# Attention fused with routed gates: the third batch finished from PSUM, and idle products in two gaps of TensorE

## The diff under test

`finish_most`, which took three tiles of batch 2 from PSUM to `attn`, multiplied them by the gates and added x, is gone. Each of the tiles 8 to 15 now gets one operation that multiplies PSUM, the inverse row sum and the gate, and x is added in three operations: for tiles 8 to 11, for 12 to 14 and for 15. Batch 2 is stored after one signal in place of two. TensorE gets a turn of eight idle products ahead of the scores of tile 5, and another between the last pair and the transposes of tile 7.

```diff
--- before.py
+++ after.py
@@ -287,7 +287,7 @@
             parts = [(b * TB, (b + 1) * TB) for b in range(B - 1)] + [(NT - TB, NT - 1), (NT - 1, NT)]
             for b in [0, 2, 1, 3, 4]:
                 first, end = parts[b]
-                sp.wait_ge(result_ready[b], {B - 2: 2, B - 1: TB - 1}.get(b, 1))
+                sp.wait_ge(result_ready[b], 1)
                 sp.dma_start(out_tiles[:, first:end, :], gate_tok[:, first:end, :]).then_inc(stored, 16)
             sp.wait_ge(stored, 16 * (B + 1))
 
@@ -763,20 +763,6 @@
                                 row_inv[:, tiles].unsqueeze(2).broadcast_to([P, TB, D]), ALU.mult
                                 ).then_inc(attn_ready, 1)
 
-            def finish_most(b):
-
-                first, end = b * TB, (b + 1) * TB - 1
-                tiles = slice(first, end)
-                dve.wait_ge(prob_ready, end)
-                link(v.reciprocal(row_inv[:, tiles], row_sum[:, tiles]))
-                dve.wait_ge(attn_psum, end)
-                link(v.tensor_tensor(attn[:, tiles, :], attn_bank[b % 2][:, 0:(TB - 1) * D].rearrange("p (i d) -> p i d", d=D),
-                                     row_inv[:, tiles].unsqueeze(2).broadcast_to([P, TB - 1, D]), ALU.mult))
-                dve.wait_ge(gates_loaded[b], 16)
-                link(v.tensor_tensor(gate_tok[:, tiles, :], attn[:, tiles, :], gate_tok[:, tiles, :], ALU.mult))
-                v.tensor_tensor(gate_tok[:, tiles, :], gate_tok[:, tiles, :], x[:, tiles, :], ALU.add
-                                ).then_inc(result_ready[b], 1)
-
             def attend(n, first, end):
                 if n < end:
                     mask_zeros(n)
@@ -784,8 +770,6 @@
                     find_max(n)
                 if n == NT - TB:
                     finish_attention(1)
-                if n == NT:
-                    finish_most(B - 2)
 
             square_xT(ON_PE - 1)
             for i in range(ON_PE * TB, NT):
@@ -862,25 +846,43 @@
                 attend(n, EARLY, NT)
 
 
-            dve.wait_ge(prob_ready, NT)
-            link(v.reciprocal(row_inv[:, NT - TB - 1:NT], row_sum[:, NT - TB - 1:NT]))
-            dve.wait_ge(gates_loaded[B - 1], 16)
+            third, last = (B - 2) * TB, (B - 1) * TB
+
+            def invert_sums(first, end):
+
+                dve.wait_ge(prob_ready, end)
+                link(v.reciprocal(row_inv[:, first:end], row_sum[:, first:end]))
 
             def multiply(n):
 
-                where = spare_attn_bank if n < NT - TB else last_attn_bank[n % TB]
-                dve.wait_ge(attn_psum, n + 1)
-                v.scalar_tensor_tensor(out=gate_tok[:, n, :], in0=where[:, 0:D], scalar=row_inv[:, n:n + 1],
+                b, q = divmod(n, TB)
+                if b == B - 1:
+                    where = last_attn_bank[q][:, 0:D]
+                elif q == TB - 1:
+                    where = spare_attn_bank[:, 0:D]
+                else:
+                    where = attn_bank[b % 2][:, q * D:(q + 1) * D]
+                dve.wait_ge(gates_loaded[b], 16)
+                dve.wait_ge(attn_psum, max(n, third + TB - 2) + 1)
+                v.scalar_tensor_tensor(out=gate_tok[:, n, :], in0=where, scalar=row_inv[:, n:n + 1],
                                        in1=gate_tok[:, n, :], op0=ALU.mult, op1=ALU.mult).then_inc(prod_ready, 1)
 
-            first = NT - TB - 1
-            multiply(first)
-            for n in range(first, NT):
-                if n + 1 < NT:
-                    multiply(n + 1)
-                dve.wait_ge(prod_ready, n - first + 1)
-                done = result_ready[B if n == NT - 1 else n // TB]
-                v.tensor_tensor(gate_tok[:, n, :], gate_tok[:, n, :], x[:, n, :], ALU.add).then_inc(done, 1)
+            def add_input(first, end, done):
+
+                dve.wait_ge(prod_ready, end - (B - 2) * TB)
+                v.tensor_tensor(gate_tok[:, first:end, :], gate_tok[:, first:end, :], x[:, first:end, :], ALU.add
+                                ).then_inc(done, 1)
+
+            invert_sums(third, NT - 2)
+            for n in range(third, last + 1):
+                multiply(n)
+            add_input(third, last, result_ready[B - 2])
+            multiply(NT - 3)
+            invert_sums(NT - 2, NT)
+            multiply(NT - 2)
+            add_input(last, NT - 1, result_ready[B - 1])
+            multiply(NT - 1)
+            add_input(NT - 1, NT, result_ready[B])
 
         @block.tensor
         def _(pe):
@@ -1039,6 +1041,9 @@
                 last.then_inc(attn_psum, 1)
 
             def attend(n):
+                if n == 5:
+                    pe.wait_ge(order_ready, 1)
+                    keep_busy(1, route_bank)
                 if n < EARLY:
                     scores(n)
                 if n == EARLY - 2:
@@ -1130,6 +1135,7 @@
             for n in range(EARLY + 1, EARLY + RING):
                 scores(n)
             pe.wait_ge(mixed_ready, PAIRS)
+            keep_busy(1, probT_bank[(EARLY + 1) % 2])
             for n in range(EARLY, NT + 1):
                 if n < NT:
                     transpose_prob(n)
```

## The program it belongs to

```python
xn = _layernorm(x, axis=-1)
# attention within each batch
scores = einsum(q, k) * SCALE
masked = jnp.where(jnp.tril(scores) == 0, -jnp.inf, scores)
s = einsum(softmax(masked), v)
# gates: each token goes to the nearest of 8 experts
h = rms_norm(xn) @ up_w[e]; a, g = split(h)
ffn = (a * silu(g)) @ down_w[e] + xn
x = x + s * _silu(ffn)
```

## Baseline

| what | us |
|---|---|
| median of 3 runs (lowest to highest) | 90.2 (89.65 to 90.68) |
| profiled execution, its own time | 89.97 |
| span of the profiled execution | 88.2 |
| last product of TensorE ends, in the span | 83.83 |
| last addition of VectorE ends, in the span | 85.20 |
| start to start of two L873 in a row | 0.26 |
| mean granted TensorE clock, as a share of full | 0.987 |
| busy shares PE, DVE, ACT, POOL | 88%, 74%, 55%, 60% |

### One profiled run, no edit

How to read it: one execution, slowest core, us unless ns; L and a number is a source line. 1 busy time by engine, 2 the same in 40 slices (tenths; PEclk the granted TensorE clock), 3 DMA queues, 4 the chain that set the end, 5 groups by cost and what they waited for, 6 DMA issues and landing times.

```text
span 88.2 us, 2092 instructions
## 1 busy us (share of the span) xinstructions
PE 77.6 (88%) x604; PEld 68.0 (77%) x604; DVE 65.5 (74%) x230; ACT 48.6 (55%) x139; POOL 52.8 (60%) x86
## 2 busy tenths in 40 slices
PE   0797999969997999999999999999998979999900
PEld 0786999725575798889999999999995739598800
DVE  0299956799999980886777767787763799999960
ACT  0636897478534979615344556435433588858300
POOL 6956577991008778778773087876866760199300
PEclk9999999999999999999999999999999999999995
DMA  0892699999992323324234000111110101974065
GB/s 29 243 256 69 168 359 250 353 317 347 275 289 86 99 91 119 99 87 119 80 99 123 7 30 30 60 60 37 60 59 30 60 33 34 271 203 124 0 182 175
DMA packets 12059, 11.93 MB, mean 135 GB/s; under 512 B 1033, under 2 KB 9745, under 8 KB 12049
## 3 DMA queue, kind: packets, MB, share of 16 engines
q1 hardware_dynamic: 10464, 8.59, 32.1%
q0 software_dynamic: 1280, 3.15, 11.5%
q10 hardware_dynamic: 304, 0.07, 0.5%
HBM read 7.61 MB, written 4.19 MB: 134 GB/s over the span
## 4 chain that ended last, share of the span: by engine, by line
PE 61%; DVE 15%; issue 9%; ACT 7%; POOL 3%; DVEq 0%; POOLq 0%
PE banks L1099 22%; PE banks L1121 12%; PE banks L1001 8%; PE banks L893 5%; PE banks L1037 4%; DVE pen L743 3%; PE banks L1013 2%; PE banks L925 2%; PE banks L1071 2%; DVE gate_tok L873 2%; POOL xs L359 1%; ACT L407 1%; DVE gate_tok L776 1%; ACT xnT L450 1%; PE banks L935 1%
## 5 line engine op out<-in xcount | busy, mean ns | idle before, releaser
L1099 PE MATMUL banks<-rowsT,up_cur 128*128 x184 | 24.5, 276 | 0.3 <-DVE hidT L844 0.2
L1099 PEld LDWEIGHTS banks<-rowsT,up_cur 128*128 128x128 f32 x184 | 22.4, 192 | 0.7 <-issue 0.7
L384 POOL DMA_INDIRECT rows<-rows_dram,token_of x16 | 16.2, 1011 | 10.8 <-DVE token_of L706 6.2
L389 POOL DMA_INDIRECT gate_dram<-gate,token_of x16 | 16.0, 1002 | 9.1 <-ACT gate L541 8.8
L534 ACT ACTIVATE silu_g<-banks 128x256 f32<-128x256 f32 x23 | 8.8, 384 | 16.7 <-PE banks L1099 16.7
L844 DVE TENSOR_TENSOR hidT<-banks,silu_g 128x256 f32<-128x256 f32 x23 | 9.8, 425 | 9.6 <-ACT silu_g L534 8.2
L1121 PE MATMUL banks<-down,hidT 128*128 x92 | 14.0, 277 | 0.3 <-DVE rows L851 0.3
L1121 PEld LDWEIGHTS banks<-down,hidT 128*128 128x128 f32 x92 | 12.0, 192 | 0.9 <-issue 0.9
L1001 PE MATMUL banks<-xnT,zT 128*128 128x128 f32 (+3 forms) x32 | 11.4, 452 | 1.2 <-ACT zT L411 0.7
L1037 PE MATMUL banks<-values,probT 128*128 128x128 f32 x80 | 12.2, 283 | 0.1
L1037 PEld LDWEIGHTS banks<-values,probT 128*128 128x128 f32 x80 | 10.2, 191 | 1.5 <-ACT probT L418 1.2
(11 more groups left out here) (124 smaller groups left out, 124.8 us busy)
## 6 DMA issues: line engine op xcount, KB each, us to landing
up<-in_L_ffn_up_w_dram SPq DMA_DIRECT2D x1, 2048.0 KB, 9.3
rows_dram<-rows_out SPq DMA_DIRECT2D x4, 512.0 KB, 4.3
x<-in_L_attn_x_dram SPq DMA_DIRECT2D x4, 256.0 KB, 4.1
gate_tok<-gate_dram SPq DMA_DIRECT2D x4, 256.0 KB, 4.5
out_dram<-gate_tok SPq DMA_DIRECT2D x3, 256.0 KB, 2.3
rows<-rows_dram,token_of POOLq DMA_INDIRECT x16, 2.8
gate_dram<-gate,token_of POOLq DMA_INDIRECT x16, 2.2
out_dram<-gate_tok SPq DMA_DIRECT2D x1, 192.0 KB, 2.6
```

Of the source, the lines that this page charges most:

```text
L384: g.indirect_dma_start(rows[:, t, :], None, rows_dram, bass.IndirectOffsetOnAxis(token_of[:, t:t + 1], 0)).then_inc(gathered[t], 16)
L389: g.indirect_dma_start(gate_dram, bass.IndirectOffsetOnAxis(token_of[:, t:t + 1], 0), gate[:, t, :], None).then_inc(scattered, 16)
L1099: last = m.matmul(up_bank[t % 2][:, c * P:(c + 1) * P], up_cur[:, t % 3, c * P:(c + 1) * P], tile_at(rowsT, tiles[t]), start=True, stop=True)
```

## On the chip

Faster: a run takes 1.3% less time than it did.

The changed kernel takes 88.78 us (median of 4 runs, 88.52 to 89.28) where the kernel before took 89.93 us in the same comparison (89.35 to 90.68): a ratio of 0.987 with a 95% interval of 0.982 to 0.991, so it is faster by 0.9 to 1.8%. The profiled execution took 88.88 us, with a span of 87.1 us and a mean granted clock of 0.999. Some executions of each kernel fall into a slower state; the ratios compare the others alone, the medians take in all, and two profiles, of the changed kernel with the store of batch 2 held back and of the one in which VectorE is made to add second, are of slow executions (mean granted clocks 0.969 and 0.982).

What follows compares the result with a forecast made beforehand. The prediction took VectorE, busy without pause to 85.20 us, and the one store queue behind it to bound the end: 90.2 us less 0.8 for the tail plus 0.1 for idle products gives 89.5 us, range 88.7 to 90.4 us.

Steps and rivals of the forecast that it cites:

- VectorE's end: VectorE's last addition, for the last tile: ends about 84.4 us in place of 85.20, held by TensorE; gives 0.8 us.
- What bounds the end: Last stores on one queue: transfers run back to back from about 84.4 to 87.5 us and move with batch 2's store.
- The sum: Whole kernel: 90.2 - 0.8 + 0.1 = 89.5 us, the tail's gain taken as 0.8 us.
- The queue's 1.0 us: Store queue at the end: batch 2 ready at 82.6 us in place of 83.61, which gives 1.0 us.
- Who gets SBUF first: VectorE's addition for batch 2 waits for GpSimd's L399 until about 82.0 us and ends at 82.6 us.
- The idle products: Two TensorE pauses of 0.46 and 0.62 us: turns take 0.7 to 0.9 us; about 0.1 us reaches the end.
- The slower way out: Both idle turns delay TensorE in full, 0.4 us each plus loop time: 91.2 us; slower by over 1% had 0.10.

## Review

### Why the prediction was right, and which of its steps were not

**Main cause.** The kernel became faster because batch 2 was ready for its store sooner, so that the stores no longer piled up on one queue behind the last addition. Measured from VectorE's read of the token order, a fixed point behind the head of the program at some 25 us, batch 2 had its x at 56.2 us in place of 58.4 us, and the span ended 2.0 us behind VectorE's last addition in place of 3.0 us. Two runs show it from both sides. With the stores of batches 2 and 1 held back to the moment at which they left before, and all else as changed, the kernel took 90.34 us, a ratio of 1.0015 (0.997 to 1.006) to the kernel before: all of the gain was gone, though VectorE still ended 0.6 us earlier. With nothing changed in the kernel before but the order of the stores, so that batch 1 did not wait behind batch 2, the ratio was 0.990 (0.985 to 0.996), though VectorE ended no earlier. The full change had 0.987 (0.982 to 0.991), 88.78 us.

The traces add that the freed queue lets VectorE's new end count. The end of the span, in us from the read of the token order:

| | stores pile up | stores don't pile up |
|---|---|---|
| VectorE's end as before | 63.0 (the kernel before) | 62.6 (only the order of the stores changed) |
| VectorE's end as changed | 63.1 (changed, store held back) | 61.35 (the kernel after) |

The new end of VectorE alone brings nothing, the free queue alone 0.4 us, and both together 1.65 us. These are single executions; in the times 0.990 and 0.987 can't be told apart.

**What bounds the end.** The prediction read the end of the span as a block of transfers that moves with the store of batch 2. That held for the kernel before: the block ran at 270 to 300 GB/s from 84.4 to 87.5 us, broke up into separate stretches after, and came back when the stores were held. In the kernel after it is no longer the queue that bounds the end but VectorE's last addition: behind the last store of 64 KB, with an empty queue, the span ended 2.0 us after it. The Trainium skill, "DMA: Bandwidth & Descriptors", section "Anatomy of one DMA — SWDGE (gpsimd) path", puts a fixed cost of about 2.0 us, besides its bytes, on a transfer issued from GpSimd. These stores are issued by SyncE and not on that path, yet the trace comes near: about 1.0 us from the addition to the first data, 0.2 us for the 64 KB and 0.8 us behind them, so some 1.8 us besides the bytes.

**The sum.** This step was mis-sized. The prediction took 1.0 us from the queue and 0.8 us from VectorE's end, and let the smaller one decide, as if the two limits had been level before. They had not. In the kernel before with only its stores in another order, no store waited for another, and the span still ended 2.6 us behind the last addition. By that, VectorE's end at 85.20 us would have allowed an end at 87.8 us, and the queue held it to 88.2 us: VectorE had 0.4 us of slack. Its limit then fell by 1.2 us and not by 0.8 us (62.6 to 61.35 us in the table): 0.6 us by the earlier last addition, and 0.6 us because three of the four tiles of batch 3 were ready 0.9 us before the last one where it had been 0.2 us, so that less was left to move. Slack and gain together are 1.6 us, so VectorE's end could not limit the gain. The queue's 1.0 us was the term that counts, if VectorE's addition waits for GpSimd's as predicted. The kernel with the new tail but without the idle products, in whose trace it did wait, has just this: the span ended 62.0 us behind the read of the token order where it was 63.0 us before. Timed, that kernel had 0.991 (0.987 to 0.995). Of the 0.45 us by which the forecast gain of 0.7 us fell short of the measured 1.15 us, the smaller of two terms made 0.2 us and the idle products, set down at 0.1 us and free, another 0.1 us; the rest would fit the next point, but no timed run shows it.

**Who gets SBUF first.** The prediction had VectorE's addition of x to batch 2 wait for GpSimd's addition of x to batch 1 and end 1.0 us ahead of before. In the profile after it did not wait: it was issued at 81.28 us, just as GpSimd's multiplication ended (80.05 + 1.28 = 81.33 us), took 0.68 us, and GpSimd's addition came second and took 1.68 us, where it takes 1.27 us alone. Batch 2 was ready 2.2 us ahead of before. The mechanism was read rightly from the rows: in the run without the idle products, where GpSimd's addition had begun 0.27 us ahead, the same addition of VectorE took 1.55 us and ended 0.55 us behind GpSimd's. Alone it takes 0.68 us, so it waits for all but the last 0.1 us or so of the other. (The prediction took the 0.42 us left of the old addition of 384 columns for about its cost alone; alone such an addition took 0.56 us.) What failed is the winner. By the prediction's own figures the two additions would have met at about 80.75 and 80.78 us, and it gave the other outcome no chance; in the traces they start within 0.1 to 0.3 us of each other, and the landing of the gates moves them by as much. What the order is worth stays open: with one wait added that makes VectorE add second the kernel had 0.983 (0.977 to 0.990), with one that makes it first 0.982 (0.977 to 0.988). The products that read PSUM were not slowed: five of them took 1.39 us beside GpSimd's multiplication, so they started 0.26 us apart, as they had before with GpSimd idle. The Trainium skill, "GPSIMD Engine Reference", section "Specifications", says that GpSimd shares its SBUF interfaces with VectorE and contends with VectorE's instructions that have two SBUF inputs; the trace agrees, with 1.55 us for two inputs in SBUF and no slowing with one in PSUM.

**VectorE's end.** It was forecast to come 0.8 us earlier, at 84.4 us, held by TensorE. It came 0.6 us earlier (59.4 in place of 60.0 us) and was indeed held by TensorE, with 0.92 and 0.20 us of waiting for the last two tiles. With the stores held back this brought nothing. That it counts once the stores no longer pile up is shown by the right column of the table, 62.6 against 61.35 us, in single traces.

**The idle products.** The estimate was 0.7 to 0.9 us for a turn, 0.2 to 0.4 us sticking out, and 0.1 us lost at the end. A turn took 0.61 us, and in both gaps what follows started where it would have anyway, 0.04 and 0.13 us behind the last idle product. Alone on the kernel before, the two turns had a ratio of 1.001 (0.997 to 1.005) to it. That they give no clock was right as far as the interval reaches: the granted clock was 1.00 in both stretches before.

**The slower way out**, turns that delay TensorE in full, did not come about.

**How near it was.** The measured 88.78 us lies 0.08 us inside the low end of the range, 88.7 us, and the forecast gave within 1% a chance of 0.53 and faster by over 1%, as it came out, 0.37. The direction and the mechanism were forecast; that the range still held the time, with all the misses on one side, was in part luck.

### What to carry to other kernels

When a span ends in transfers, look at whether they run back to back: if they do, the last operation of an engine may have slack (0.4 us here), and the gain lies in an earlier first store or in an order of stores that follows readiness, which here gave 1.0% (0.4 to 1.5%) with one edited list. Once the stores no longer pile up, what counts is how many bytes become ready last: leave a small store for the end. Where two limits stand at different times, work out both new ends and take the later one; the smaller of two gains is not the gain. Where VectorE and GpSimd both work on SBUF near the end, ask which one comes first at their meeting point, and give both outcomes a chance; here the times could not tell what it is worth.

### What the runs showed of the hardware that was not expected

TensorE can be slower in one execution than in another while the profile's granted clock shows full, its level of 2.4 GHz, in both. In the head, which is the same in both kernels, the four transposes of the first batch took 0.61 us before and 0.99 us after; the granted clock is 1.00 from 7 to 9 us in both. The eight idle products just ahead, which wait for no data, took 0.89 us before and 1.06 us after, where such a turn takes 0.61 us later in the program; so it was the pace of TensorE that differed, and not the data. These are the rows after; before, the operation of the second row began at 8.12 us:

```profile
7.61 0.99 PE L918 MATMUL banks<-ident,rows_out 128*128 128x128 f32 x4
...
8.63 0.60 ACT L450 ACTIVATE xnT<-banks 128x512 f32<-128x512 f32 x1 [0.95 <-PE banks L918]
```

It shifted all that follows by some 0.5 us, as much as half of the gain under study. The spans of two single executions could therefore not have sized this change; distances from a fixed point behind the head could. Why the slower pace lasted longer in one execution than in the other, no run here shows.
